# A spacer instruction on the POOL queue of a mixture-of-experts kernel: its operation changed from add to pow

## The chip, the cores and the metric

The kernel runs on one core of a Trainium2 chip. A core has TensorE (PE in the profile), VectorE (DVE), ScalarE (ACT), GpSimd (POOL) and SyncE (SP, which here only issues transfers), each with its own instruction queue; they meet through semaphores. The metric is the device time of one execution of the whole kernel in microseconds; lower is better.

## The reference

Six layers run one after the other on x, a float32 array of 4 x 1024 tokens of 128 values, each layer adding its result to x:

```
x = x + 0.5 * moe_gelu(layernorm(x));    x = x + state_space(layernorm(x));   x = x + 0.5 * moe_gelu(layernorm(x))
x = x + 0.5 * moe_swiglu(layernorm(x));  x = x + rwkv(layernorm(x));          x = x + 0.5 * moe_swiglu(layernorm(x))

moe_gelu:    logits = (x @ gate_w + gate_b) / 0.9; the best 2 of 8 experts per token, softmax over the two
             expert e: gelu(x @ w1[e] + b1[e]) @ w2[e] + b2[e]    (128 -> 512 -> 128); a layer norm on the weighted sum
moe_swiglu:  probs = softmax(x @ wg.T); the best 2 of 8 experts, their weights made to sum to one
             expert e: (silu(x @ w1[e].T) * (x @ w3[e].T)) @ w2[e].T   (128 -> 256 -> 128)
```

The two other layers are a linear recurrence with gates (state_space) and a linear attention with a state for each of 16 heads (rwkv). The change lies in the mixture layers only.

## The kernel before

x stays in SBUF as 32 groups of 128 tokens. Three calls of `mixture` (line 309) compute the four mixture layers: one for the first gelu layer ("gelu0" here), one for the second gelu layer and the swiglu layer behind it ("gelu1"), one for the last swiglu layer ("swiglu1"). In the trace the tiles of the first two calls both begin with `gelu_`, those of the third with `swiglu_`.

A mixture layer computes only the chosen experts. The 32 groups are cut into four parts (4, 12, 12 and 4 groups in gelu0; 4, 12, 8, 8 and then 8, 12, 8, 4 in gelu1; 8, 12, 8, 4 in swiglu1), so that the routing of one part runs beside the expert products of another. For each part p:

- `power(p)` (line 1156, POOL) computes the reciprocal deviations of the layer norm, `normalise(p)` on DVE applies them, PE transposes the tokens (`turn_tokens`) and computes the logits, and DVE (`route`, `places`, `table`) works out the slots of every token (`index`).
- `send(p)` (line 1180, POOL) scatters the normalised tokens into `slots_x` in DRAM, sorted by expert: two indirect transfers for each group of 128 tokens.
- The products run over tiles of 128 slots, four tiles (BODY) to an iteration; there are 23 iterations in gelu0 and in swiglu1, 46 in gelu1. SP, in program order, fills four weight buffers for the next iteration (line 507) and loads four tiles of tokens two iterations ahead (`load`, line 499). At the first load that touches part p it waits at lines 518 and 519 until every transfer of `send(p)` has landed. In gelu0 part 1 is first touched by load 3; in gelu1 part 1 by load 3, part 5 by load 28 and part 6 by load 36; in swiglu1 part 1 by load 5. PE transposes a loaded half set (`turn_set`, line 597, matmuls at line 602), multiplies by the first weights (line 611) and then by the second (line 622). ACT and DVE evict, and ACT stores results to `slots_y`.
- `fetch(p, q)` (line 1193, POOL) gathers the results of four groups back from `slots_y`: two times four indirect transfers. ACT (`scale_lower`) and DVE (`combine`, `norm`, `finish`) weigh and add them to x; `final_power` on POOL gives the last norm's reciprocal deviations of the gelu layers.

All of POOL's work stands in one hand-written order from line 1213 on; POOL executes it strictly in that order. Where DVE, ACT and PE do their routing work is written in tables by iteration (`beside`).

Between runs of RUN = 4 indirect transfers POOL calls `rest()` (line 1172). In every place but a few of the gelu calls, where it does a piece of useful work instead (`shift`, line 1166, eight times a call), `rest` executes one small instruction that writes a tile nobody reads (`pause`, 128 x 4) and waits for its own completion. `send(0)` has no rest, and neither have the last fetches of a call.

Of the kernel before, what the change touches and what calls it, by code (L numbers as in the profile page):

```python
# [9 lines left out]
ALU = mybir.AluOpType  # L10
# [7 lines left out]
SUB = TILE // P  # L18
# [290 lines left out]
def mixture(nc, name, kinds, x, res, ident, slots_x, slots_y, spare, begun=None, prefetch=(), block_diag=None, out=None, start=None):  # L309
# [38 lines left out]
    with ExitStack() as ctx:  # L348
# [58 lines left out]
        pause = L.sb("pause", [P, SUB])  # L407
# [747 lines left out]
        def _(pool):  # L1155
# [8 lines left out]
            rests, shifts = Steps(pool, rested, 0), Steps(pool, shifted, 0)  # L1164

            def shift():

                xt = x[:, shifts.n * SUB:(shifts.n + 1) * SUB, :]
                shifts.step(pool.tensor_tensor(xt, xt, res["post_b"][:, :].rearrange("p (a d) -> p a d", a=1).broadcast_to([P, SUB, D]), ALU.add))
                shifts.settle()  # L1170

            def rest(shifting=False):

                if gelu and shifting and shifts.n < GROUPS // SUB:
                    shift()
                    return
                rests.step(pool.tensor_tensor(pause[:, :], res["ones"][:, 0:SUB], res["neg_half"][:, 0:SUB], ALU.add))
                rests.settle()

            def send(p, groups=None):  # L1180

                pool.wait_ge(index_ready, p + 1)
                if begun:
                    pool.wait_ge(begun[f"slots_zeroed{p}"], 16)
                for g in groups or range(PART_GROUPS[p]):
                    for k in range(TOP):
                        n = g * TOP + k
                        if p and n and n % RUN == 0:
                            rest(shifting=p == PARTS - 1)
                        pool.indirect_dma_start(slots_x[:, :], bass.IndirectOffsetOnAxis(index[p][:, k, g:g + 1], 0),  # L1190
                                                tokens[p][:, g, :], None).then_inc(sent[p], 16)

            def fetch(p, q, beside_products=True, choices=range(TOP)):

                for k in choices:
                    for g in range(q * SUB, (q + 1) * SUB):
                        if beside_products and g % RUN == 0:
                            rest(shifting=p == 1)
                        pool.indirect_dma_start(back[p][k][:, g, :], None, slots_y[0:(SLOT0[p] + PART_TILES[p]) * P, :],  # L1199
                                                bass.IndirectOffsetOnAxis(index[p][:, k, g:g + 1], 0)).then_inc(came[p][q][k], 16)  # L1200
# [738 lines left out]
```

## Time and profile before

| what | value |
|---|---|
| median of 3 runs | 1342.27 us (1337.6 to 1343.6) |
| time of the profiled execution | 1342.27 us |
| its span, first to last instruction | 1340.5 us |
| PE busy | 1015.1 us (76%), mean granted clock 0.895 |
| DVE, ACT, POOL busy | 764.6, 559.9, 753.4 us (57, 42, 56%) |
| chain that ended last, by engine | PE 5%, DMA 4%, DVE 2%, issue 2%, POOL 2% (the page follows it back to 1111 us only) |

The chain covers only the last call, so it can't be read for the whole kernel; the calls gelu0 (about 10 to 290 us) and gelu1 (about 380 to 847 us) are read from the time-ordered rows of each engine. "Idle before" is the time for which an engine stood still ahead of an instruction, and the arrow names what ended it. "issue" means that the engine waited for nothing that the profile shows. PEclk 1.00 is 2.4 GHz and 0.50 is 1.2 GHz.

### The profile page before, as it was taken

To read this page: it belongs to the slowest core of one execution; us is meant where nothing else is said; L and a number is where in the kernel's file an instruction comes from. 1 tells how busy PE (TensorE), PEld (TensorE's weight loads), DVE (VectorE), ACT (ScalarE), POOL (GpSimd) and SP (SyncE) were. 2 spreads that over 40 slices of the span, in tenths; PEclk is the share of its full clock that TensorE was granted. 3 is DMA by queue.
4 is the path that set the end of the run, shared out by engine and by line. 5 is a ranking of instruction groups with operands and counts; after the bars stand their busy time and mean duration, and the time that the engine had idled before them with its cause. 6 is when DMAs were issued, how large, how long until landed. Compare 5 with 4: busy or idle time off the path is not lost. (4 is left out here: it accounts for less than half of the span.)

```text
span 1340.5 us, 28236 instructions
## 1 busy us (share of the span) xinstructions
PE 1015.1 (76%) x6835; PEld 848.7 (63%) x6836; DVE 764.6 (57%) x2839; ACT 559.9 (42%) x1653; POOL 753.4 (56%) x802
## 2 busy tenths in 40 slices
PE   2599998716757699997778586299879875598892
PEld 2599897712347699997778586134343434588882
DVE  4533335458685244664658344469977977465542
ACT  0256666537514366763333133252255131233441
POOL 2657483641036555775767675265626643776555
PEclk9899999958868799998989698599989995799996
DMA  7958687500004466764676486000000000588884
GB/s 225 292 187 261 222 257 236 170 20 0 0 12 170 160 226 232 236 218 144 217 227 222 149 269 192 12 0 0 1 0 0 0 0 15 181 266 266 262 272 138
DMA packets 198793, 199.71 MB, mean 149 GB/s; under 512 B 22213, under 2 KB 140311, under 8 KB 198679
## 3 DMA queue, kind: packets, MB, share of 16 engines
q1 hardware_dynamic: 123138, 136.22, 30.0%
q0 software_dynamic: 16384, 33.59, 8.8%
q10 hardware_dynamic: 59156, 28.57, 7.5%
q8 instruction: 48, 0.79, 0.2%
q14 instruction: 67, 0.54, 0.1%
HBM read 52.44 MB, written 49.02 MB: 76 GB/s over the span
## 5 line engine op out<-in xcount | busy, mean ns | idle before, releaser
L611 PE MATMUL gelu_hb<-gelu_xsT,gelu_weights 128*128 128x128 f32 x2208 | 306.2, 284 | 7.7 <-issue 7.5
L611 PEld LDWEIGHTS gelu_hb<-gelu_xsT,gelu_weights 128*128 128x128 f32 x2208 | 281.9, 200 | 8.6 <-issue 7.9
L708 ACT ACTIVATE gelu_hid<-gelu_hb,gelu_weights 128x128 f32<-128x128 f32 x736 | 209.8, 370 | 128.2 <-PE gelu_hb L611 116.7
L1190 POOL DMA_INDIRECT slots_x<-gelu_xn,gelu_index x176 | 172.7, 981 | 109.1 <-DVE gelu_index L921 58.8
L622 PE MATMUL gelu_ob<-w,gelu_hid 128*128 x1472 | 198.3, 279 | 0.1
L622 PEld LDWEIGHTS gelu_ob<-w,gelu_hid 128*128 128x128 f32 x1472 | 183.0, 196 | 0.4 <-issue 0.3
L961 DVE TENSOR_TENSOR gelu_ys<-gelu_ob,bias 128x128 f32<-128x128 f32 x184 | 51.4, 290 | 214.0 <-PE gelu_ob L622 203.0
L602 PE MATMUL gelu_turn<-ident,gelu_xs 128*128 128x128 f32 x276 | 58.7, 296 | 67.5 <-DMA gelu_xs<-slots_x 61.3
L1850 POOL TENSOR_TENSOR rwkv_tw<-rwkv_tw,rwkv_qr 128x512 f32<-128x512 f32 x64 | 79.5, 1274 | 52.8 <-DVE rwkv_tw L1809 43.9
L611 PE MATMUL swiglu_hb<-swiglu_xsT,swiglu_weights 128*128 128x128 f32 x736 | 99.2, 279 | 0.4 <-DMA swiglu_weights<-s 0.4
L701 ACT COPY gelu_xsT<-gelu_turn 128x256 f32<-128x256 f32 x138 | 51.7, 374 | 110.9 <-PE gelu_turn L602 108.7
L611 PEld LDWEIGHTS swiglu_hb<-swiglu_xsT,swiglu_weights 128*128 128x128 f32 x736 | 91.0, 195 | 1.2 <-issue 0.9
L952 DVE TENSOR_TENSOR gelu_hid<-gelu_sil,gelu_hb 128x256 f32<-128x256 f32 x92 | 38.1, 419 | 83.8 <-ACT gelu_sil L712 56.7
L602 PEld LDWEIGHTS gelu_turn<-ident,gelu_xs 128*128 128x128 f32 x276 | 33.5, 149 | 78.1 <-DMA gelu_xs<-slots_x 63.9
L1199 POOL DMA_INDIRECT raw_s<-slots_y,gelu_index x72 | 70.1, 973 | 21.7 <-issue 16.8
L952 DVE TENSOR_TENSOR swiglu_hid<-swiglu_sil,swiglu_hb 128x256 f32<-128x256 f32 x92 | 38.5, 419 | 76.2 <-ACT swiglu_sil L712 42.2
L1190 POOL DMA_INDIRECT slots_x<-swiglu_xn,swiglu_index x64 | 62.7, 980 | 31.5 <-issue 15.8
L1809 DVE TENSOR_TENSOR_SCAN rwkv_tw<-rwkv_qd,rwkv_carry,rwkv_bank_a 128x512 f32<-128x512 f32 x64 | 76.7, 1265 | 0.0
L1158 POOL TENSOR_TENSOR gelu_rstd<-gelu_ve,neg_half 128x4 f32<-128x4 f32 (+2 forms) x12 | 19.9, 1655 | 85.3 <-DVE gelu_ve L826 85.1
L712 ACT ACTIVATE gelu_sil<-gelu_hb 128x256 f32<-128x256 f32 x92 | 35.1, 382 | 70.9 <-PE gelu_hb L611 60.8
L712 ACT ACTIVATE swiglu_sil<-swiglu_hb 128x256 f32<-128x256 f32 x92 | 35.2, 382 | 69.0 <-PE swiglu_hb L611 66.8
L622 PE MATMUL gelu_ob<-s,gelu_hid 128*128 x368 | 58.7, 284 | 6.8 <-DVE gelu_hid L952 6.0
(375 smaller groups left out, 1994.2 us busy)
## 6 DMA issues: line engine op xcount, KB each, us to landing
gelu_weights<-w SPq DMA_DIRECT2D x184, 258.0 KB
gelu_weights<-s SPq DMA_DIRECT2D x92, 256.0 KB
swiglu_weights<-s SPq DMA_DIRECT2D x92, 256.0 KB
gelu_xs<-slots_x SPq DMA_DIRECT2D x69, 256.0 KB
slots_y<-gelu_ys ACTq DMA_DIRECT2D x138, 128.0 KB
swiglu_xs<-slots_x SPq DMA_DIRECT2D x23, 256.0 KB
slots_y<-swiglu_ys ACTq DMA_DIRECT2D x46, 128.0 KB
slots_x<-zeros SPq DMA_DIRECT2D x2, 1984.0 KB, 13.0
```

The costliest lines, as they stand in the source:

```text
L602: last = pe.transpose(turn[:, j * P:(j + 1) * P], xs[:, odd * BODY + half * SET + j, :], ident[:, :])
L611: last = pe.matmul(hb[j][:, c * P:(c + 1) * P], weights[:, j, c * P:(c + 1) * P], xsT[j // SET][:, j % SET, :], start=True, stop=True)
L622: last = pe.matmul(o, hid[:, r, c * P:(c + 1) * P], w2[:, bass.ds(e, 1), c, :].rearrange("p a d -> p (a d)"), start=c == 0, stop=c == CH[k ...
L701: act.copy(xsT[half][:, :, :], turn[:, 0:SET * P].rearrange("p (j d) -> p j d", j=SET)).then_inc(set_ready, 1)
L708: last = act.activation(hid[:, j % RING, c * P:(c + 1) * P], hb[j][:, c * P:(c + 1) * P], ACT.Gelu, bias=weights[:, j, FF + c:FF + c + 1])
L712: act.activation(sil[:, j, :], hb[j][:, 0:FI], ACT.Silu).then_inc(sil_ready, 1)
L952: dve.tensor_tensor(hid[:, j % RING, 0:FI], sil[:, j, :], hb[j][:, FI:2 * FI], ALU.mult).then_inc(hid_ready, 1)
L961: dve.tensor_tensor(y, o, res["bias"][:, bass.ds(es[n] * D, D)], ALU.add).then_inc(y_done, 1)
L1190: pool.indirect_dma_start(slots_x[:, :], bass.IndirectOffsetOnAxis(index[p][:, k, g:g + 1], 0), tokens[p][:, g, :], None).then_inc(sent[p] ...
L1199: pool.indirect_dma_start(back[p][k][:, g, :], None, slots_y[0:(SLOT0[p] + PART_TILES[p]) * P, :], bass.IndirectOffsetOnAxis(index[p][:, k ...
L1809: dve.tensor_tensor_scan(tw[b][:, j % 2, 1:TILE + 1], q["d"][b][:, :], bank_a[b][:, :], carry[b][:, j:j + 1], ALU.mult, ALU.add).then_inc( ...
L1850: pool.tensor_tensor(T(b, 2), tw[b][:, j % 2, 0:TILE], q["r"][b][:, :], ALU.mult).then_inc(S["m_done"], 1)
```

## The change

The spacer instruction of `rest` raises a column of ones to the power -0.5 instead of adding -0.5 to it. The tile, its shape, the two inputs, the semaphore and the wait are the same, and the tile is still read by nobody. No instruction is added, removed or moved on any engine.

```
@@ -1174,7 +1174,7 @@
                 if gelu and shifting and shifts.n < GROUPS // SUB:
                     shift()
                     return
-                rests.step(pool.tensor_tensor(pause[:, :], res["ones"][:, 0:SUB], res["neg_half"][:, 0:SUB], ALU.add))
+                rests.step(pool.tensor_tensor(pause[:, :], res["ones"][:, 0:SUB], res["neg_half"][:, 0:SUB], ALU.pow))
                 rests.settle()
```

## Rows read from the trace of the kernel before

**Rows 1.** POOL's groups by line, shapes apart: busy us, mean ns | idle before, releasers

```profile
L1177 POOL TENSOR_TENSOR gelu_pause<-ones,neg_half 128x4 f32<-128x4 f32 x60 | 12.8, 214 | 23.3 <-DMA slots_y<-gelu_ys 22.4
...
L1158 POOL TENSOR_TENSOR gelu_rstd<-gelu_ve,neg_half 128x12 f32<-128x12 f32 x4 | 9.1, 2287 | 14.4 <-DVE gelu_ve L826 14.4
...
L1162 POOL TENSOR_TENSOR gelu_e<-e_temp,gelu_diff 128x4 f32<-128x4 f32 x3 | 3.1, 1044 | 0.1
...
L1177 POOL TENSOR_TENSOR swiglu_pause<-ones,neg_half 128x4 f32<-128x4 f32 x21 | 4.4, 209 | 18.2 <-DMA slots_y<-swiglu_ys 17.9
L1158 POOL TENSOR_TENSOR gelu_rstd<-gelu_ve,neg_half 128x4 f32<-128x4 f32 x4 | 4.1, 1024 | 66.0 <-DVE gelu_ve L826 66.0
```

**Rows 2.** Waits of SP's queue, whole run: us in total, times, longest us

```profile
SPq L523 <- DMA slots_x<-gelu_xn,gelu_index: 42.2, 4, 19.5
```

**Rows 3.** POOL in order of time, end of send(1) in gelu1: start us, us

```profile
437.22 0.21 POOL L1177 TENSOR_TENSOR gelu_pause<-ones,neg_half 128x4 f32<-128x4 f32 x1
...
441.54 0.96 POOL L1190 DMA_INDIRECT slots_x<-gelu_xn,gelu_index  x1 [0.31 <-issue]
```

**Rows 4.** SP in order of time, the first load of a part (five of them)

```profile
79.51 0.39 SPq L499 DMA_DIRECT2D gelu_xs<-slots_x  x1
...
443.86 0.39 SPq L499 DMA_DIRECT2D gelu_xs<-slots_x  x1
...
672.88 0.41 SPq L499 DMA_DIRECT2D gelu_xs<-slots_x  x1
...
753.07 0.41 SPq L499 DMA_DIRECT2D gelu_xs<-slots_x  x1
...
1185.15 0.41 SPq L499 DMA_DIRECT2D swiglu_xs<-slots_x  x1
```

**Rows 5.** PE in order of time, its first instruction behind such a load or wait

```profile
84.85 0.38 PE L602 MATMUL gelu_turn<-ident,gelu_xs 128*128 128x128 f32 x2
...
446.76 0.69 PE L602 MATMUL gelu_turn<-ident,gelu_xs 128*128 128x128 f32 x2 [12.65 <-DMA gelu_xs<-slots_x]
...
610.93 1.11 PE L578 MATMUL gelu_side<-ident,gelu_xn 128*128 128x128 f32 x4 [6.78 <-DVE gelu_xn L833]
...
755.97 0.69 PE L602 MATMUL gelu_turn<-ident,gelu_xs 128*128 128x128 f32 x2 [13.42 <-DMA gelu_xs<-slots_x]
...
1188.34 0.38 PE L602 MATMUL swiglu_turn<-ident,swiglu_xs 128*128 128x128 f32 x2
```

**Rows 6.** POOL in order of time, where a stretch of its queue ends or begins

```profile
166.63 1.27 POOL L1169 TENSOR_TENSOR x<-x,post_b 128x512 f32<-128x512 f32 x1 [15.65 <-DMA slots_y<-gelu_ys]
...
270.77 1.03 POOL L1199 DMA_INDIRECT gelu_back_small<-slots_y,gelu_index  x1 [0.19 <-issue]
...
578.59 0.19 POOL L1177 TENSOR_TENSOR gelu_pause<-ones,neg_half 128x4 f32<-128x4 f32 x1 [1.89 <-DMA slots_y<-gelu_ys]
...
607.42 2.31 POOL L1158 TENSOR_TENSOR gelu_rstd<-gelu_ve,neg_half 128x12 f32<-128x12 f32 x1
...
693.88 0.94 POOL L1199 DMA_INDIRECT gelu_back_small<-slots_y,gelu_index  x1 [0.30 <-issue]
...
834.30 0.95 POOL L1199 DMA_INDIRECT gelu_back_small<-slots_y,gelu_index  x1 [0.30 <-issue]
...
1320.39 0.94 POOL L1199 DMA_INDIRECT swiglu_back_small<-slots_y,swiglu_index  x1 [0.97 <-DMA slots_y<-swiglu_ys]
1329.34 0.94 POOL L1199 DMA_INDIRECT swiglu_back_small<-slots_y,swiglu_index  x1 [0.30 <-issue]
```

**Rows 7.** DVE in order of time, combine(3, 1) of gelu1

```profile
697.90 1.13 DVE L997 SCALAR_TENSOR_TENSOR raw_s<-gelu_back_small,gelu_own,raw_s 128x128 f32<-128x128 f32 x4
```

**Rows 8.** DVE in order of time, the last combine of swiglu1

```profile
1331.83 1.14 DVE L997 SCALAR_TENSOR_TENSOR swiglu_back_small<-swiglu_back_small,swiglu_own 128x128 f32<-128x128 f32 x4 [8.60 <-DMA swiglu_back_small<-slots_y,swiglu_index]
```

**Rows 9.** Window behind a stop: length, PE, PEld, DVE, ACT, POOL busy, PEclk, DMA, GB/s

```profile
446.70:452.00 5.30, 5.24 (x25) 5.24 (x26) 0.00 (x0) 1.58 (x5) 0.71 (x1) 0.50 0.48 172
```

**Rows 10.** The page's costliest groups, the first products of the last call

```profile
L611 PE MATMUL swiglu_hb<-swiglu_xsT,swiglu_weights 128*128 128x128 f32 x736 | 99.2, 279 | 0.4 <-DMA swiglu_weights<-s 0.4
```

More of the change, by code:

```diff
@@ L1176, in rest @@
                     return
-                rests.step(pool.tensor_tensor(pause[:, :], res["ones"][:, 0:SUB], res["neg_half"][:, 0:SUB], ALU.add))
+                rests.step(pool.tensor_tensor(pause[:, :], res["ones"][:, 0:SUB], res["neg_half"][:, 0:SUB], ALU.pow))
                 rests.settle()
```

## The prediction

> **What bounds the kernel now.** I read the page first: no engine is above 76% of the span, so the time is set by hand-overs, and the question is at which of them the POOL queue is the one that comes last. Then I read POOL's groups by line, for what the pause costs and what a pow costs; then the waits of SP's queue, which tell where token loads wait for POOL; and last the time-ordered rows of POOL, SP, PE and DVE around each such place.
>
> The pause is executed 81 times, 60 in the gelu calls and 21 in the last call, at 214 and 209 ns [rows 1]. It is strictly in POOL's order, and the next indirect transfer starts only when it has completed: the pause at 437.22 is followed by four gathers or scatters at about 1.27 us each, the last one starting at 441.54 [rows 3]. So a longer pause delays everything behind it on POOL by its full increase, until POOL comes to a wait in which it stood idle anyway.
>
> SP's queue waits 42.2 us at line 523 for the scatters of POOL, in four waits, the longest of 19.5 us [rows 2]. (The program's wait for POOL is at line 518; the profile puts the stop down to the instruction behind the last wait.) PE then stands still for its tokens: 12.65 us at 446.76 and 13.42 us at 755.97 [rows 5]. There, POOL is the bound and its pauses lie on the path.
>
> **The change part by part.** Nothing moves; one instruction takes longer, 81 times. Its new duration isn't in the trace for these very inputs, but pow of the same shape is: 1024 ns for the layer norm's reciprocal deviations (base near one, the same exponent column), 1044 ns for the gates (base e^(1/0.9)) [rows 1]. Two different sets of inputs cost the same, so I take the cost to be independent of data: 1.04 us against 0.21 us, +0.83 us a pause. The bound from above is the same row; from below it is zero, if a base of exactly one were as cheap as an add. I take the row of pow.
>
 The pow rows speak against it: from 4 to 12 columns pow grows from 1024 to 2287 ns, 158 ns a column [rows 1]. So this rule is a rival with a small chance only.
>
> If all 81 lay on the path, it would be 81 x 0.83 = 67 us. I went through POOL's queue from wait to wait; a stretch counts only where what it ends in is late for somebody, and less the slack there.
>
> 1. gelu0, send(1), 5 pauses (24 transfers, one rest after every fourth): +4.15 us at the token load of 79.51 [rows 4]. PE used these tokens at 84.85 without a stop [rows 5]. Where PE was waiting for such a load it went on 2.9 us after its issue (443.86 to 446.76 [rows 4, 5]), so the tokens were there at 82.4 and 2.4 us are slack. +1.7.
> 2. gelu0, fetch(2), 4 pauses, then twelve, then eight transfers without one. The last fetch begins at 270.77 straight behind (0.19 us, issue [rows 6]), and the layer's end follows from it. +3.3.
> 3. gelu1, send(1), 5 pauses. The load at 443.86 starts 2.3 us after the last scatter (441.54 [rows 3]) and PE stands still for it. All of it: +4.15.
> 4. gelu1, power(5) at 607.42: POOL gets to it late, since behind the wait that ended at 578.59 there are 4 pauses in its queue [rows 6]; DVE's normalise(5) and PE's transposes wait for it, PE 6.78 us [rows 5]. +3.3. The two pauses before 578.59 go into its idle time of 1.89 us.
> 5. gelu1, send(5), 5 pauses, the load at 672.88 [rows 4], again with PE stopped. +4.15.
> 6. gelu1, from the fetches of part 3 to send(6). The fetches have 4 pauses (+3.3); their last transfer starts at 693.88 [rows 6] and lands, as the last one of the run does, 2.5 us after its start (1329.34 to 1331.83 [rows 6, 8]), at 696.4. DVE takes it at 697.90 [rows 7], slack 1.5, so DVE comes to the statistics of part 6 by 1.8 us later. From there POOL has 7 pauses (4 in fetch(4), 3 in send(6)) up to the end of send(6), 5.8 us, and the load at 753.07 and PE wait for it (13.42 us). +7.6.
> 7. gelu1, last fetches, 2 pauses, POOL busy through to the last one (834.30, 0.30 us, issue [rows 6]). +1.65.
> 8. swiglu1, send(1), 5 pauses: +4.15 at the load of 1185.15; PE used the tokens at 1188.34, 0.3 us after they could be there (1185.15 + 2.9) [rows 4, 5]. +3.8.
> 9. swiglu1, fetch(2), 2 pauses, 1.65, less the 0.97 us that POOL stood idle at 1320.39 for a store, of which 0.3 is the usual issue gap [rows 6]: +1.0.
>
> These hold 43 pauses. The sum is 1.7 + 3.3 + 4.15 + 3.3 + 4.15 + 7.6 + 1.65 + 3.8 + 1.0 = 30.65 us. The other 38 pauses are covered: each stretch that holds them ends in a wait of POOL for an index from DVE or a store of results which is longer than what they add. The longest such wait is 15.65 us (it covers the 7 pauses of send(2) and fetch(0) in gelu0), the shortest is the 1.89 us above [rows 6]. If that cover were gone, each would cost 0.83 us. Between two of the nine places PE is the bound and works without a gap, so I expect no stop to be won back.
>
> The profiled execution took 1342.27 us, which is the median of the runs shown too. 1342.3 + 30.7 = 1373 us.
>
> One cost is left out of the sum. Behind the stop that ended at 446.76 PE's granted clock was 0.50, the 1.2 GHz level, for the next 5.3 us [rows 9]; its two transposes there took 0.69 us against 0.38 at full clock [rows 5]. The stops that only grow longer pay this already. At three places (1, 6 and 8) PE would stop for 2 to 4 us where it now runs through. If each of these brought the low clock for as long, half of 5.3 us would be lost, 2.65 us each, 8 us in all. Stops of that length are not in the rows, so zero and 8 us are the two ends, and I take zero.
>
> **The rivals.**
> - *A pow of exactly one is short.* A base of one may take an early exit. For it: no row has just this input. Against it: the first layer norm's variances are near one and the row for that exponent is no cheaper than the other. A pause of 0.2 to 0.4 us would cost at most 0.2 x 43 = 9 us, and at nearly no increase, as by the skill's rule too, the time is 1342 to 1348.
> - *The stops are won back.* SP loads two iterations ahead, and the waits of the layers overlap, so that a delay at one place might be absorbed at the next. For it: SP's first load of a part isn't the last thing that PE needs. Against it: PE's idle of 12.65 and 13.42 us directly behind. Only places 2, 7 and 9, the ends of the calls, would then be left for certain: 3.3 + 1.65 + 1.0 = 6 us, 1348.
> - *Everything is serial.* If the covers failed, 67 us: 1409. Against it are POOL's waits.
> - *The longer pause makes it faster.* Its place would be the DMA engines: with four scatters or gathers per 6.1 us instead of per 5.3, the weight loads on SP's queue would be through earlier. The Trainium skill, page DMA: Bandwidth & Descriptors, section SWDGE vs HWDGE vs iDMA, says that software-made and hardware-made descriptors feed different queues in a DMA engine, between which it goes round-robin, so fewer gathers do leave turns to the weights. The price by the profile: in the last call's 23 iterations PE waited 0.4 us for weights [rows 10], in all 92 at that rate 1.6 us; that is all such a gain could take away. It decides only if the nine places cost less than 1.6 us together, and ends at 1341, or somewhat below if the evictions on DVE gain too.
>
> **How the numbers follow.** The forecast mechanism, with all or most of the nine places, has 0.78: 1373. Its own range is 1358 (four of the nine places half absorbed) to 1387 (low clock behind the new stops, 8 us, and seven covers gone, 6 us). Everything serial 0.04: 1409. A short pow 0.09 and stops won back 0.05: 1342 to 1349. Faster through the DMA engines 0.04. Half a per cent is 6.7 us, about what a measurement of this kernel can tell from no change. So slower by more than that 0.82, within it 0.14, faster 0.04. The range that leaves out about 2 in 10 is 1354 to 1388.
>
> **What would show it.** In the profile after, line 1177 stands at about 1.04 us x81, 84 us of POOL instead of 17; if it is at 0.2 to 0.4 us, the first step was wrong. SP's waits at line 523 grow from 42 us by about 4 for each of the loads named; PE's stops in front of line 602 at loads 3 and 36 of gelu1 read 17 and 20 us or more. POOL's waits for indices and stores get shorter, its issue gaps stay. The call gelu0 ends some 5 us later, gelu1 some 26 us later, and the two layers between keep their length. If a stop at a later load shrinks by what an earlier one grew, the sum is wrong by that.

## The result, and the profile of the changed kernel

| | before | after |
|---|---|---|
| median of the timed runs | 1342.52 us (1337.6 to 1343.6) | 1374.45 us (1371.82 to 1377.14) |
| ratio, 95% interval | | 1.0239 [1.0215, 1.0262] |
| the profiled execution: time, span | 1342.27, 1340.5 us | 1379.39, 1377.6 us |
| mean granted PE clock | 0.895 | 0.887 |

The change costs 2.4%, +31.9 us between the medians (29 to 35 us by the interval); the forecast was +30.7. The profiled execution of the changed kernel was 5 us above the median of its timed runs, so its trace shows some 37 us, and what it shows at single places is read beside a second trace of the same kernel further down.

POOL's groups by line, after (busy us, mean ns | idle before), beside [rows 1]:

```profile
L1177 POOL TENSOR_TENSOR gelu_pause<-ones,neg_half 128x4 f32<-128x4 f32 x60 | 62.8, 1046 | 13.1 <-DMA slots_y<-gelu_ys 12.1
...
L1177 POOL TENSOR_TENSOR swiglu_pause<-ones,neg_half 128x4 f32<-128x4 f32 x21 | 22.4, 1068 | 13.1 <-DMA slots_y<-swiglu_ys 12.7
```

A spacer takes 1.05 us instead of 0.21, on the row of pow that the prediction took. POOL's idle time ahead of spacers, 23.3 and 18.2 us before, is 13.1 and 13.1: this is where a part of the covered spacers went.

The waits of SP's queue, after (us in total, times, longest), beside [rows 2]:

```profile
SPq L523 <- DMA slots_x<-gelu_xn,gelu_index: 63.3, 4, 25.7
...
SPq L523 <- DMA slots_x<-swiglu_xn,swiglu_index: 4.8, 1, 4.8
```

42.2 us became 63.3, and the last call has a wait of 4.8 us. The first load of a part, SP in order of time, after (start us, us), beside [rows 4]:

```profile
83.11 0.39 SPq L499 DMA_DIRECT2D gelu_xs<-slots_x  x1
...
453.49 0.39 SPq L499 DMA_DIRECT2D gelu_xs<-slots_x  x1
...
690.53 0.41 SPq L499 DMA_DIRECT2D gelu_xs<-slots_x  x1
...
780.66 0.40 SPq L499 DMA_DIRECT2D gelu_xs<-slots_x  x1
...
1217.46 0.41 SPq L499 DMA_DIRECT2D swiglu_xs<-slots_x  x1
```

They are later than before by 3.6, 9.6, 17.7, 27.6 and 32.3 us: the loss arrives in steps, at the places named. PE behind them, after (in brackets the stop ahead of the instruction), beside [rows 5]:

```profile
86.00 0.44 PE L602 MATMUL gelu_turn<-ident,gelu_xs 128*128 128x128 f32 x2 [3.29 <-DMA gelu_xs<-slots_x]
...
456.35 0.69 PE L602 MATMUL gelu_turn<-ident,gelu_xs 128*128 128x128 f32 x2 [16.34 <-DMA gelu_xs<-slots_x]
...
624.30 1.12 PE L578 MATMUL gelu_side<-ident,gelu_xn 128*128 128x128 f32 x4 [9.93 <-DVE gelu_xn L833]
...
693.36 0.69 PE L602 MATMUL gelu_turn<-ident,gelu_xs 128*128 128x128 f32 x2 [12.29 <-DMA gelu_xs<-slots_x]
...
783.43 0.69 PE L602 MATMUL gelu_turn<-ident,gelu_xs 128*128 128x128 f32 x2 [17.92 <-DMA gelu_xs<-slots_x]
...
1220.35 0.69 PE L602 MATMUL swiglu_turn<-ident,swiglu_xs 128*128 128x128 f32 x2 [3.87 <-DMA swiglu_xs<-slots_x]
```

The stops of 12.65, 6.78 and 13.42 us grew to 16.3, 9.9 and 17.9. For the load of 672.88 (place 5) PE's row of before is

```profile
675.78 0.69 PE L602 MATMUL gelu_turn<-ident,gelu_xs 128*128 128x128 f32 x2 [7.66 <-DMA gelu_xs<-slots_x]
```

so that stop grew from 7.66 to 12.29 us. At 86.00 and 1220.35 stand stops of 3.3 and 3.9 us where PE ran through. These two matter below, since a lower clock follows them: the transposes at 1220.35 take 0.69 us instead of 0.38, and behind 86.00 the clock falls within a microsecond.

**The places, one by one.** There are 92 token loads on SP, in the same order in every kernel. Subtracting the start of each in the profiled execution of before from its start in another kernel's gives how late that kernel is at that point; the table has the increase of this number (median over a few loads) at each place. "drift" adds up the stretches between places. Place 6 is split at load 32 of gelu1: 6a is what the fetches of part 3 delay, 6b is fetch(4) and send(6). "back" is what is won back behind 6b until the call ends. Place 9 lies behind the last load: there it is the difference of the spans less that at the last load. (Since each step is a median over a few loads, a row adds up to the difference of the spans only within about 1 us; in pow12 the last load alone is 6 us later than the loads before it, which no column holds.)

```
 us             1     2     3     4     5    6a    6b  back     7     8   drift
predicted     1.7   3.3  4.15   3.3  4.15   1.8   5.8   0    1.65   3.8   0
after         3.5   3.9   4.6   3.8   4.0   3.9   6.0  -1.6   1.6   4.9  -0.8
after_again   3.0   3.7   4.3   1.0   3.9   3.5   5.9  -2.7   3.5   5.1  -4.7
exposed43     1.9   3.6   4.4   3.6   4.0   3.3   6.0  -0.6   1.6   4.8  -3.7
wideadd508    2.1   3.7   2.8   5.5   3.9   4.7   5.6  -1.8   1.8   5.3  -4.7
covered38     0.2   0.1   0.1   0.5   0.0   0.1   0.0  -0.6   1.3   0.0  -4.1
nopause      -0.7  -0.3  -1.1  -2.3  -1.7  -0.1  -1.7  -0.6  -1.0  -0.2  -5.8
fetch3       -1.4   0.0  -1.1   0.2   0.0   2.6   0.1  -1.6   2.5   0.0  -4.2
fetch3_first2 -0.2 -0.1  -0.7  -2.2   0.0   1.9   0.0  -0.5  -0.4  -0.1  -5.3
send6        -0.3   0.1   0.2  -1.3  -0.3  -0.1   6.1  -0.4  -0.5   0.0  -1.1
ends          0.3   3.1  -0.4  -2.1  -0.4   2.6  -0.1  -0.1   2.9  -0.1  -4.9
pow12        11.2   9.2   9.9   8.9  10.5   7.0  15.0  -1.5  11.2  10.0   3.8
```

One profiled execution stands behind each row, and the rows with nothing changed at a place show how far to trust them: mostly within 1 us, but 1.3 to 2.6 at places 1, 4, 6a and 7 in some of them. The negative drift is in nearly all rows, those without a slower spacer too, so the profiled execution of before was itself a few us slow in these stretches. Place 9 is 2.1 us in after, 1.9 in after_again and 1.1 in exposed43; predicted was 1.0.

### The profile page after: what moved, and what is told of

Read it like the earlier page. It is cut to its first block and busy times, and to the rows that moved or that the text cites. A ratio compares the mean times of both kernels' runs of the same rounds, so it can differ in the third digit from the quotient of the medians.

```text
span 1377.6 us, 28236 instructions
## 1 busy us (share of the span) xinstructions
PE 1024.3 (74%) x6835; PEld 859.0 (62%) x6836; DVE 767.7 (56%) x2839; ACT 559.8 (41%) x1653; POOL 824.5 (60%) x802
## 5 line engine op out<-in xcount | busy, mean ns | idle before, releaser
L611 PE MATMUL gelu_hb<-gelu_xsT,gelu_weights 128*128 128x128 f32 x2208 | 309.5, 286 | 6.8 <-issue 6.3
L611 PEld LDWEIGHTS gelu_hb<-gelu_xsT,gelu_weights 128*128 128x128 f32 x2208 | 284.9, 202 | 7.9 <-issue 6.9
L1177 POOL TENSOR_TENSOR gelu_pause<-ones,neg_half 128x4 f32<-128x4 f32 x60 | 62.8, 1046 | 13.1 <-DMA slots_y<-gelu_ys 12.1
L622 PE MATMUL gelu_ob<-s,gelu_hid 128*128 x368 | 59.8, 288 | 10.5 <-DVE gelu_hid L952 10.2
```

The source lines that it names most:

```text
L611: last = pe.matmul(hb[j][:, c * P:(c + 1) * P], weights[:, j, c * P:(c + 1) * P], xsT[j // SET][:, j % SET, :], start=True, stop=True)
L622: last = pe.matmul(o, hid[:, r, c * P:(c + 1) * P], w2[:, bass.ds(e, 1), c, :].rearrange("p a d -> p (a d)"), start=c == 0, stop=c == CH[k ...
```

## The experiments

Times with their own kernel before, which ran on the same chip in the same call (1338.9 to 1339.4 us; the first comparison gave 1342.5). The last column is the ratio less one times that median.

| kernel | spacers | median us | ratio [95%] | against before, us |
|---|---|---|---|---|
| exposed43 | pow at the 43 counted | 1374.96 | 1.0287 [1.0258, 1.0317] | +38 [35, 42] |
| covered38 | pow at the other 38 | 1337.23 | 0.9986 [0.9964, 1.0009] | -2 [-5, +1] |
| after_again | the change again | 1373.62 | 1.0261 [1.0242, 1.0280] | +35 [32, 38] |
| wideadd | add, 128x484 | 1371.0 | 1.0257 [1.0226, 1.0287] | +34 [30, 38] |
| wideadd508 | add, 128x508 | 1372.88 | 1.0261 [1.0239, 1.0283] | +35 [32, 38] |
| fetch3 | pow at 4 in fetch(3) | 1341.93 | 1.0024 [1.0008, 1.0041] | +3.2 [1.1, 5.5] |
| fetch3_first2 | pow at the first 2 of these | 1341.48 | 1.0015 [0.9993, 1.0037] | +2.0 [-0.9, 5.0] |
| send6 | pow at 7 up to send(6) | 1343.86 | 1.0038 [1.0018, 1.0057] | +5.1 [2.4, 7.6] |
| ends | pow at 8, the calls' ends | 1345.08 | 1.0051 [1.0034, 1.0069] | +6.8 [4.6, 9.2] |
| pow12 | pow, 128x12, all 81 | 1444.68 | 1.0787 [1.0769, 1.0806] | +105 [103, 108] |
| nopause | none | 1331.96 | 0.9962 [0.9943, 0.9981] | -5.1 [-7.6, -2.5] |
| without43 | only the 38 | 1335.16 | 0.9963 [0.9948, 0.9978] | -5.0 [-7.0, -2.9] |

### Which spacers cost: the 43, or all 81

exposed43 and covered38 choose the operation by the spacer's number within its call (lines move down by 3 or 4). SLOW holds the 43 for one and the 38 for the other. Code is shown shortened: `0..4` stands for a list of numbers, and a row of dots for the arguments as they were.

```
+SLOW = {'gelu0': [0..4, 12..15], 'gelu1': [0..4, 12..15, 19..34, 42, 43], 'swiglu1': [0..4, 19, 20]}
-                rests.step(pool.tensor_tensor(pause[:, :], ..., ALU.add))
+                op = ALU.pow if rests.n in SLOW.get(name, ()) else ALU.add
+                rests.step(pool.tensor_tensor(pause[:, :], ..., op))
```

> Only the 43 pauses of the nine places of the prediction are pow, the other 38 stay add. Theory (delay of POOL at the nine places only): the whole difference, 1342.5 + 31 = 1373 us, within 3 us of the changed kernel's 1374.5. Rival A (every longer pause costs its share, wherever it stands): 43/81 of the 31.9 us, 17 us, 1359 us. Rival B (the covers are partly gone, since the delays of several stretches add up): between the two, 1362 to 1369.

> Only the 38 pauses that the prediction called covered are pow. Theory: POOL's waits absorb them, 1342 to 1344 us, no change that can be measured. Rival A (each costs its share): 38/81 of 31.9 us, 15 us, 1357 us. Rival B (some covers too short, above all the three pauses of send(2) in the last call, which stand ahead of power(3) behind a wait of 2.99 us): 1345 to 1350.

The 43 cost all of it, +38 us, and the 38 nothing that can be measured. The waits of SP's queue in exposed43:

```profile
SPq L526 <- DMA slots_x<-gelu_xn,gelu_index: 62.4, 4, 25.7
...
SPq L526 <- DMA slots_x<-swiglu_xn,swiglu_index: 5.5, 1, 5.5
```

and in covered38:

```profile
SPq L526 <- DMA slots_x<-gelu_xn,gelu_index: 43.4, 4, 19.7
...
SPq L526 <- DMA slots_x<-swiglu_xn,swiglu_index: 0.4, 1, 0.4
```

The first reads as after does, the second as before does (42.2 us, and 0.5 us in the last call). So the count of 43, and with it the covers, is shown for this size of spacer.

### Is it the duration, or something about pow

The spacer stays an add and gets so many columns that it takes as long as the pow; its two inputs are one column each, read again for every element:

```
-        pause = L.sb("pause", [P, SUB])
+        pause = L.sb("pause", [P, WIDTH_OF_PAUSE])
-                rests.step(pool.tensor_tensor(pause[:, :], res["ones"][:, 0:SUB], res["neg_half"][:, 0:SUB], ALU.add))
+                wide = [P, WIDTH_OF_PAUSE]
+                rests.step(pool.tensor_tensor(pause[:, :], res["ones"][:, 0:1].broadcast_to(wide), res["neg_half"][:, 0:1].broadcast_to(wide), ALU.add))
```

> All 81 pauses stay adds, but of 128 x 484 instead of 128 x 4, which by the rows of before (214 ns at 4 columns, about 1084 ns for an add at 512) should last about 1.04 us, as the pow does. Theory (only the duration of the pause matters): 1373 to 1376 us, the changed kernel's time. Rival (something particular to pow, such as a switch of code ahead of or behind it that no row shows, costs extra): the wide add is faster than the changed kernel by over 3 us. Rival the other way (a wide instruction disturbs DVE by reading and writing more): slower than the changed kernel by over 3 us.

> All 81 pauses are adds of 128 x 508. The add of 484 columns lasted 999 and 1016 ns where pow lasts 1046 and 1068, and its kernel took 1371.0 us. 24 columns more should bring it to the pow's duration. Theory (duration alone counts): 43 x 0.045 us = 2 us more than 1371, 1373 us, within 3 us of the changed kernel on the same chip. Rival (pow has a cost of its own behind its duration): 4 us or more below the changed kernel.

> The changed kernel once more, so that it stands beside the others of this study on one chip. Theory: 1373 to 1377 us. With 43 exposed pauses alone at 1375.0 us against 1338.85 us before, the whole change should be within 3 us of that; if the 38 covered pauses cost something on top of the exposed ones, it is 1378 us or more.

At 484 columns the add took 999 and 1016 ns, a little short of the pow, and its kernel's median was 3.4 us below that of the change (1374.45), just past the mark of 3 us that was set for a cost particular to pow. By duration alone 43 spacers that are some 0.05 us shorter explain 2 us of it, so the width was set to 508. POOL's group in wideadd508:

```profile
L1181 POOL TENSOR_TENSOR gelu_pause<-ones,neg_half 128x508 f32<-128x508 f32 x60 | 62.5, 1042 | 14.4 <-DMA slots_y<-gelu_ys 13.5
```

and of after_again, the changed kernel once more:

```profile
L1177 POOL TENSOR_TENSOR gelu_pause<-ones,neg_half 128x4 f32<-128x4 f32 x60 | 63.2, 1053 | 12.0 <-DMA slots_y<-gelu_ys 11.0
```

Within 1%, and the ratios are equal, 1.0261 both. So the duration accounts for the whole loss, to within the intervals of some 3 us. A smaller cost of pow's own is not excluded, the less so as the wide add also slows instructions of VectorE (last section).

The two kernels also give the price of each operation by size: the add grows from 214 ns at 4 columns to 1042 at 508, 1.6 ns a column; pow by 158 ns a column. The Trainium skill, page GPSIMD Engine Reference, section 3.1, counts about 2.6 cycles an element for a `tensor_tensor`. The wide adds here fit a cost of that order; a column of pow costs a hundred times as much as one of theirs.

### Place 6a, the step that was sized too small

The prediction gave the fetches of part 3 only 1.8 us; the table has 3.3 to 4.7. fetch3 makes only their four spacers slow, send6 the seven behind them:

```
+SLOW = {'gelu1': [24, 25, 26, 27]}        (fetch3)
+SLOW = {'gelu1': [28, ..., 34]}           (send6)
+SLOW = {'gelu1': [24, 25]}                (fetch3_first2)
```

> Pow only in the 4 pauses of fetch(3, 0) and fetch(3, 1) of the gelu1 call (the first half of place 6). The prediction's sizing (last transfer lands 2.5 us after its start, slack 1.5 us): the loads from 32 on come 1.8 us later than before. New theory (under load the gathers land about 4.4 us after their start, so that already combine(3, 0), after two pauses, has no slack and DVE stops before both combines): 3.3 to 3.9 us later, and DVE shows a wait for the landing in front of combine(3, 0). Total time before + 2 or + 4 us; the trace's offsets tell more than the total.

> Pow only in the 7 pauses of fetch(4) and send(6) of the gelu1 call (the second half of place 6). All theories: the load at 753.07 comes 5.8 us later, PE's stop grows by as much. Theory (nothing is won back): total + 5.8 us. Rival (PE's pace behind the stop wins a part back, as the offsets of the changed kernel suggest, which fall by 1.6 us from load 36 to load 45): total + 4 us.

Both traces show their step clean: 2.6 us from load 32 on in fetch3 and nothing at load 36; in send6 nothing at 32 and 6.1 us at 36, where PE's stop, 13.42 us before, is (PE, send6):

```profile
759.74 0.69 PE L605 MATMUL gelu_turn<-ident,gelu_xs 128*128 128x128 f32 x2 [17.57 <-DMA gelu_xs<-slots_x]
```

The sum of the two, 8.7 us at the loads, is more than the 7.6 predicted, and it is 6a that is too large. Where does it come from? POOL, DVE and PE in the profile of after, in order of time. First the last gather that combine(3, 0) needs:

```profile
702.72 0.94 POOL L1199 DMA_INDIRECT gelu_back_small<-slots_y,gelu_index  x1 [0.30 <-issue]
```

then combine(3, 0) and combine(3, 1) on DVE:

```profile
707.10 1.15 DVE L997 SCALAR_TENSOR_TENSOR raw_s<-gelu_back_small,gelu_own,raw_s 128x128 f32<-128x128 f32 x4 [1.66 <-DMA gelu_back_small<-slots_y,gelu_index]
...
719.45 1.13 DVE L997 SCALAR_TENSOR_TENSOR raw_s<-gelu_back_small,gelu_own,raw_s 128x128 f32<-128x128 f32 x4
```

and PE between them:

```profile
708.36 0.44 PE L602 MATMUL gelu_turn<-ident,gelu_xs 128*128 128x128 f32 x2 [1.03 <-DMA gelu_xs<-slots_x]
...
711.48 1.16 PE L622 MATMUL gelu_ob<-s,gelu_hid 128*128 x4 [1.78 <-DVE gelu_hid L952]
...
713.37 0.69 PE L602 MATMUL gelu_turn<-ident,gelu_xs 128*128 128x128 f32 x2 [0.73 <-issue]
```

The same two rows before:

```profile
683.35 0.94 POOL L1199 DMA_INDIRECT gelu_back_small<-slots_y,gelu_index  x1 [0.30 <-issue]
...
687.80 1.14 DVE L997 SCALAR_TENSOR_TENSOR raw_s<-gelu_back_small,gelu_own,raw_s 128x128 f32<-128x128 f32 x4
```

The prediction watched combine(3, 1), with 1.5 us of slack. But combine(3, 0), ten us earlier, had next to none: before, 4.45 us passed from the start of the last gather to it without a wait, and after, the data was usable only 4.4 us behind that start (702.72 to 707.10), so DVE stops for 1.66 us. PE stops three times in short succession: 1.03 us for a token load, 1.78 us for DVE's eviction, and 0.73 us; before, it stopped twice there, for 1.5 and 0.5 us. Then its clock falls. combine(3, 1) itself (719.45) waits for no gather at all: it is 21.55 us later than in [rows 7], of which 17.65 were there before place 6 and 3.9 are new. The clock in the stretches of 2 us behind it, after (length, busy us and count of PE, PEld, DVE, ACT, POOL, then PEclk, DMA share, GB/s):

```profile
708.00:710.00 2.00, 1.33 (x10) 1.14 (x10) 1.90 (x12) 0.37 (x1) 1.67 (x3) 1.00 0.85 286
710.00:712.00 2.00, 0.52 (x2) 0.53 (x3) 1.81 (x7) 0.06 (x1) 1.72 (x2) 0.89 0.76 271
712.00:714.00 2.00, 1.26 (x6) 0.97 (x6) 0.80 (x2) 0.32 (x1) 1.39 (x3) 0.50 0.61 183
714.00:716.00 2.00, 2.00 (x12) 2.00 (x11) 0.00 (x0) 0.57 (x2) 1.70 (x2) 0.50 0.40 115
716.00:718.00 2.00, 2.00 (x11) 2.00 (x11) 0.42 (x1) 1.46 (x5) 1.06 (x2) 0.50 0.55 169
718.00:720.00 2.00, 2.00 (x18) 2.00 (x18) 1.23 (x5) 0.59 (x2) 0.00 (x0) 0.90 0.25 96
```

A PEclk of 0.89 over 2 us means 0.44 us at the 1.2 GHz level, and so on: 6.8 us in all, with 11 or 12 matmuls in 2 us, where a full window of fetch3_first2 below has 19. At most half of the 6.8 us, 3.4 us, is lost. Before, the same stretch had 1.00 throughout. So there were two candidates for the excess, the early combine and the clock. fetch3_first2 slows only the two spacers ahead of and between combine(3, 0)'s gathers:

> Only two spacers are a pow: the one before and the one in the middle of fetch(3, 0) in gelu1 (numbers 24 and 25 of that call); all 79 others stay an add. This asks which of the two halves of fetch(3) delays part 6, and by what. Theory A (the prediction's step 6, first half): only the arrival of the last gathers at combine(3, 1) counts; two spacers move them by 1.66 us against a slack of 1.5 us, so the token loads from number 32 on are late by 0.2 us, DVE doesn't stop at combine(3, 0), and PE's clock stays 1.00 there as in the kernel before. Theory B: the loss begins at combine(3, 0): its gathers come 1.66 us later and have next to no slack, DVE stops there for about 1 us, PE stops behind it several times for about 3 us in all, and then runs for about 3 to 6 us at a granted clock of 0.50, so that DVE comes to combine(3, 1) late without waiting for its gathers. By B nearly all of what four spacers did (loads late by 2.6 us in the profile, +2.5 us in time) is there with these two: loads from 32 on late by 2 to 2.6 us, time +1.7 to +2.6 us over the kernel before. Under 0.8 us at the loads speaks for A, over 1.8 us for B.

DVE in fetch3_first2:

```profile
681.73 1.14 DVE L1000 SCALAR_TENSOR_TENSOR raw_s<-gelu_back_small,gelu_own,raw_s 128x128 f32<-128x128 f32 x4 [1.33 <-DMA gelu_back_small<-slots_y,gelu_index]
...
691.97 1.13 DVE L1000 SCALAR_TENSOR_TENSOR raw_s<-gelu_back_small,gelu_own,raw_s 128x128 f32<-128x128 f32 x4
```

and its clock behind the stop:

```profile
684.00:686.00 2.00, 0.99 (x9) 0.80 (x8) 1.97 (x10) 0.37 (x1) 1.70 (x2) 1.00 0.87 308
686.00:688.00 2.00, 0.89 (x6) 0.71 (x6) 1.18 (x4) 0.38 (x1) 1.39 (x3) 1.00 0.80 226
688.00:690.00 2.00, 2.00 (x19) 1.98 (x19) 0.35 (x1) 1.04 (x3) 1.80 (x2) 1.00 0.75 229
```

The loads from 32 on are 1.9 us late, above the 0.2 of theory A and, by its own mark of 1.8, for B. Taken alone this is weak: the same kernel is 2.2 us early at place 4, and ends, with no slower spacer here, shows the like (-2.1, then +2.6). The rows of the trace say more. The last gather starts at 677.17 and its data is used at 681.73, 4.56 us later. Without the 1.66 us of the two spacers it would have been usable at 680.07, and DVE, which came at 680.40, would not have stopped; it stopped for 1.33 us. So combine(3, 0) matters. But B's second half fell: the clock stayed at 1.00, though PE stopped three times here too (1.2, 1.2 and 0.9 us), and DVE reached combine(3, 1) with little more delay than that. In fetch3, with two spacers more, the clock did fall:

```profile
688.00:690.00 2.00, 1.29 (x6) 1.29 (x7) 0.76 (x2) 0.44 (x2) 1.46 (x2) 0.57 0.73 224
690.00:692.00 2.00, 2.00 (x13) 2.00 (x12) 0.42 (x1) 0.75 (x3) 1.63 (x2) 0.58 0.41 118
```

How the stop and the clock share the loss can be read from DVE alone, as the time from combine(3, 0) to combine(3, 1) (us; "data" is from the start of the last gather to combine(3, 0), an upper bound on the landing where DVE did not stop):

```
                data   stop at    combine(3, 0)   low clock    step 6a
                      (3, 0)     to (3, 1)                  of the table
before          4.45    0          10.10            0           -
covered38       4.63    0          10.04            0          0.1
nopause         4.71    0          10.10            0         -0.1
without43       5.36   0.79        10.05            0           -
send6           4.19   0.60        10.11            0         -0.1
fetch3_first2   4.56   1.33        10.24            0          1.9
ends            5.72   2.25        11.33           3.4         2.6
fetch3          3.93   1.09        11.46           3.4         2.6
exposed43       3.92   1.21        12.19           6.8         3.3
after_again     4.10   1.39        12.17           6.8         3.5
after           4.38   1.66        12.35           6.8         3.9
wideadd508      4.98   0.79        12.69           6.8         4.7
wideadd         4.37    0          13.24           6.8          -
```

With full clock the way between the combines takes 10.0 to 10.2 us in all six kernels, whether DVE stopped or not; with 3.4 us of low clock it takes 11.3 to 11.5, with 6.8 us 12.2 to 12.4, and 12.7 and 13.2 where wide adds slow DVE as well. In after, after_again, exposed43 and fetch3 the stop and this lengthening add up to the step within 0.2 us: 1.7 + 2.2, 1.4 + 2.1, 1.2 + 2.1 and 1.1 + 1.4. So in the changed kernel less than half of the loss at 6a is the late gather, and more than half is what follows it while the clock is low. (In wideadd508 the two make 3.4 us of 4.7, and in wideadd the clock fell with no stop of DVE at combine(3, 0), so a late gather isn't the only way to it.) The timed difference of fetch3_first2, +2.0 [-0.9, +5.0], is too small to add to it.

A warning stands in the trace of ends (next section), where no spacer near place 6 was touched. Its last gather ahead of combine(3, 0) on POOL, and the combine on DVE:

```profile
680.56 0.94 POOL L1203 DMA_INDIRECT gelu_back_small<-slots_y,gelu_index  x1 [0.30 <-issue]
...
686.28 1.14 DVE L1000 SCALAR_TENSOR_TENSOR raw_s<-gelu_back_small,gelu_own,raw_s 128x128 f32<-128x128 f32 x4 [2.25 <-DMA gelu_back_small<-slots_y,gelu_index]
```

DVE stopped here for 2.25 us, the clock was low for 3.4 us behind it, and the loads from 32 on were late by 2.6 us, with no slower spacer at all. Of the stop 1.3 us are data that took 5.7 us instead of 4.45. The other 1.0 us is DVE itself, which was 3.8 us earlier than in before, with POOL only 2.8 us earlier: a gain at place 4 that is lost again. In send6 and without43 DVE stopped there too (0.6 and 0.8 us), with no loss at load 32. So a late combine(3, 0) is passed on whatever made it late; but a step of this size at 6a can come by itself, and what the spacers add there is less sure than the single traces look. The timed runs of fetch3, +3.2 [1.1, 5.5] us, give it a size that doesn't rest on one trace, and don't exclude the 1.8 of the prediction. Those of send6, +5.1 [2.4, 7.6] us, fit its 5.8 and don't exclude the rival's 4.

### The ends of the calls

Eight spacers (places 2, 7 and 9) on pow: SLOW = {'gelu0': [12..15], 'gelu1': [42, 43], 'swiglu1': [19, 20]}.

> Pow only in the 8 pauses of the three places at the ends of the calls (places 2, 7 and 9). Theory: POOL is busy through to the end of each call there, nothing behind could win it back: 3.3 + 1.65 + 1.0 = 6 us, 1345.4 us. Rival (the last stores land later than POOL gets to its last fetch in most executions, so the pauses go into that wait): 1340 to 1342 us.

+6.8 [4.6, 9.2] us by the ratio; the prediction's terms for these places add up to 6.0. The rival by which only these would be left is excluded by the size of the whole, 32 to 35 us.

### How far the covers reach

All 81 spacers are a pow of 12 columns:

```
-        pause = L.sb("pause", [P, SUB])
+        pause = L.sb("pause", [P, MOST])
-                rests.step(pool.tensor_tensor(pause[:, :], res["ones"][:, 0:SUB], res["neg_half"][:, 0:SUB], ALU.add))
+                rests.step(pool.tensor_tensor(pause[:, :], res["ones"][:, 0:MOST], res["neg_half"][:, 0:MOST], ALU.pow))
```

> All 81 pauses are pow of 128 x 12 instead of 128 x 4, 2.29 us by the rows of before, +2.08 us a pause, 2.5 times the increase of the change. Rival (pure proportion to the changed kernel's 34 us): 1339.4 + 85 = 1425 us. Theory (waits cover only what they are long): the nine places have their slack used up once only, so they give 43 x 2.08 = 89 us less 5 us of slack and less 1.5 times the 5 us that are won back, and some covers now break: 5 pauses cost 10.4 us behind a wait of 8.65 us, 2 cost 4.2 behind 1.89, 6 cost 12.5 behind 9.90 us, and send(2) of the last call. Another 5 to 10 us: 1425 to 1435 us. If it is well below 1420 us, more is won back than the theory has.

+105 us, 1444.7 us, above the 1425 to 1435 that were expected. 43 spacers at 2.09 us more each (2304 less 214 ns) are 90 us; 81 would be 169. So some covers broke, or low clock was added. POOL's group and idle in pow12:

```profile
L1177 POOL TENSOR_TENSOR gelu_pause<-ones,neg_half 128x12 f32<-128x12 f32 x60 | 138.2, 2304 | 9.5 <-DMA slots_y<-gelu_ys 8.4
```

and the longest of DVE's waits for gathered results, which in before's trace are 4.1 us in one for the first of the two and 2.5 us in one for the second:

```profile
DVE gelu_xn L997 <- DMA gelu_xn<-slots_y,gelu_index: 27.7, 4, 8.5
...
DVE raw_s L997 <- DMA raw_s<-slots_y,gelu_index: 12.2, 3, 5.9
```

Fetches that came in time now come late for DVE's combines, so covers did break. In the table, place 7 has 11.2 us for two spacers (4.2 at 2.09 us each) and place 1 has 11.2 for five (10.5, less the slack), and the drift between the places is +3.8 where the other kernels have -1 to -6; the mean clock fell to 0.866. How the excess of some 15 us divides between broken covers and clock isn't shown. A spacer count taken at one size holds only as far as the slack does.

### Are the spacers of any use

nopause returns from rest() in place of its two lines; without43 returns only for the 43 counted ones. Only tiles that nobody reads are left unwritten.

```
-                rests.step(pool.tensor_tensor(pause[:, :], ..., ALU.add))
-                rests.settle()
+                return
```

> No pauses at all: the 81 spacer instructions are left out, the eight useful ones of each gelu call stay. Theory (POOL's queue sets the nine places, in both directions): a pause takes 0.52 us from the end of one indirect transfer to the start of the next, without it 0.30 us, so 0.22 us less for each of 43, -9 us, 1333 us; perhaps less where another wait is close behind. Rival (the spacing lets other transfers through and removing it costs as much in weight loads and stores as it gains on POOL): 1340 to 1348 us.

> The 43 pauses of the nine places are left out, the other 38 stay as in the kernel before. Theory (only the nine places count, also downwards): 1339.4 - 7 = 1332.5 us, the time of the kernel with no pause at all (1332.0 us). Rival (the pauses serve other transfers by spacing the gathers, so that keeping the covered ones helps): 1329 us or less. Rival (the gain without pauses came from somewhere else): 1337 us or more.

Without any spacer the kernel takes 1332.0 us, 0.4% less than before and 42 us less than after: it beats both. 43 times 0.22 us, the gap behind each spacer included, should give 9 us; measured were 5.1 [2.5, 7.6] and 5.0 [2.9, 7.0]. Leaving out the other 38 as well changes nothing that can be told, as it should be for covered ones. Spacing the indirect transfers brings no gain in any of these runs. (The intervals leave room for 2 or 3 us either way.)

## Why the prediction was right, and where not

- **The price of a spacer**, +0.83 us: 1046 less 214 ns, right (in the last call 1068 less 209). A base of exactly one has no early exit, in 1053 ns again.
- **Which spacers count**: 43 and 38, shown by exposed43 and covered38.
- **Places 2, 3 and 5** (3.3, 4.15, 4.15): 3.6 to 3.9, 4.3 to 4.6 and 3.9 to 4.0 in after, after_again and exposed43. Place 4 (3.3) scatters between 1.0 and 3.8 in these, and by -2.2 to +0.5 in kernels that leave it alone; it can't be judged closer. Places 7 and 9 (1.65 and 1.0): 1.6, 3.5, 1.6 and 2.1, 1.9, 1.1, with the timed sum of 2, 7 and 9 in agreement.
- **Place 6, first half, was mis-sized**: 1.8 predicted, 3.3 to 3.9 in these three traces (by the timed fetch3 3.2, between 1.1 and 5.5). The failed step is the look at combine(3, 1) alone, and low clock taken as zero. The combine before it had next to no slack; DVE stopped there for 1.2 to 1.7 us in these traces, and the stretch behind it was 2.1 to 2.2 us longer at 6.8 us of low clock. The landing time of 2.5 us, read at the quiet end of the run, was short of the 3.9 to 5.7 us at combine(3, 0); at combine(3, 1) the one trace in which DVE waited, fetch3, has 2.9, near to it. The second half, 5.8 us, was 5.9 to 6.0 and alone 6.1 in send6.
- **The low clock, taken as zero, was a cost**, within the bounds given (0 to 8 us). Places 1 and 8 show it. The clock behind their new stops, after:

```profile
86.00:88.00 2.00, 2.00 (x13) 2.00 (x14) 0.00 (x0) 0.37 (x1) 0.05 (x1) 0.73 0.86 313
88.00:90.00 2.00, 2.00 (x12) 2.00 (x11) 0.00 (x0) 1.14 (x4) 0.00 (x0) 0.50 0.39 147
90.00:92.00 2.00, 2.00 (x18) 2.00 (x17) 0.97 (x4) 0.92 (x4) 0.00 (x0) 0.91 0.36 132
...
1220.00:1222.00 2.00, 1.65 (x8) 1.65 (x9) 0.72 (x5) 0.37 (x1) 1.47 (x2) 0.54 0.69 247
1222.00:1224.00 2.00, 2.00 (x13) 2.00 (x13) 0.73 (x2) 0.39 (x2) 1.68 (x3) 0.61 0.96 314
```

  Each has 3.4 us at the 1.2 GHz level, at most 1.7 us lost. At place 1 the prediction's 1.7 and this make 3.4, and the table has 3.5; in exposed43, where the stop there was 2.2 us and the clock stayed at 1.00, it has 1.9. But after_again has 3.0 without low clock, so that this agreement is partly luck. Place 8: 3.8 + 1.7 = 5.5 against 4.9 in the table; the low clock stood there in all four kernels with these spacers slow, which lost 4.8 to 5.3. With 2.2 us at 6a, the profiled execution of after lost up to 5.6 us so. At place 1 it isn't the same each time: after_again and wideadd508 had no low clock behind stops of 2.8 and 3.1 us, and wideadd had 3.4 us of it behind one of 2.45 us.
- **"No stop to be won back"** isn't quite so: 0.6 to 2.7 us return behind place 6. But fetch3, which is late by only 2.6 us there, and wideadd508 also show 1.6 and 1.8, and covered38 and nopause, not late at all, 0.6; how much is real can't be told from one profile of each.
- **The signs.** The spacers, the shorter idle time of POOL, and the calls came out as said: gelu1 begins 5.3 us late, the last call 27.4. SP's waits grew by 21.1 us for four loads and by 4.3 in the last call, five a load rather than four. PE's stops at loads 3 and 36 of gelu1 were to read 17 and 20 us or more, and read 16.3 and 17.9 (the second 17.6 in after_again, exposed43 and send6), so the first nearly held and the second failed. PE comes to that stop 23.0 us late itself (765.5 against 742.6) and goes on 27.5 us late. For 20 us nearly all of place 6 would have to lie in the stop; but 6a delays PE too, and so moves the start of the stop.
- **The sum.** 30.7 predicted; +32 [29, 35], +35 [32, 38] and, for the 43 alone, +38 [35, 42] measured. The mechanism accounts for nearly all, and the forecast lies inside the first interval and 2 to 4 us under the two others, on the side where the two terms were too small: place 6a by 1.5 to 2.1 us in the traces (its low clock included), the low clock elsewhere by up to 3.4.
- **The rivals.** The short pow fell with the first row. The serial case is far off (1409), though pow12 leans that way. The rival through the DMA engines found no support: the Trainium skill, page DMA: Bandwidth & Descriptors, section SWDGE vs HWDGE vs iDMA, has a DMA engine take turns between the queues of software-made and of hardware-made descriptors. PE waited 0.4 us for weights in the last call before and after alike and 0.5 us in nopause, and removing all spacing made the kernel faster.

What stays open: why without spacers only 5 us are gained rather than 9; how much of the low clock at 6a the spacers bring in most executions, since one trace without slower spacers has it too; why a stop brings low clock in one execution and not in another; and why before measured 1342.5 us in the first comparison and 1339 in the others.

## What to carry to other kernels

A filler instruction on a queue that others wait for is not free because nobody reads its result. Walk the queue from wait to wait: in each stretch that ends with somebody waiting it costs its full length, in each that ends in the queue's own idle time nothing, and this holds only while the slack lasts. For a chain of consumers check the slack of the first, not only of the last, with landing times read in the same busy stretch. A new stop can bring low clock behind it, and at place 6a this cost more than the stop. And ask of each spacer whether it buys anything; here the kernel is faster without.

## What the runs showed of the hardware that was not expected

- A power costs 158 ns a column on GpSimd and an add 1.6 ns, so that a power of 4 columns takes as long as an add of 508.
- Whether a short stop of PE brought the 1.2 GHz level was not a matter of its length alone. At place 1 stops of 3.3 us (after) and 2.45 us (wideadd) were followed by 3.4 us of it, stops of 2.2, 2.8 and 3.1 us in three other kernels by none. At place 6a three stops of 1.0, 1.8 and 0.7 us, with PE busy in between, were followed by 6.8 us of it in after, three of 0.4, 1.7 and 0.8 us by 3.4 us in fetch3, and three of 1.2, 1.2 and 0.9 us by none in fetch3_first2.
- Gathered data was usable 3.9 to 5.7 us after the start of its last transfer at combine(3, 0), in the nine traces of the table in which DVE waited for it, 2.9 us at combine(3, 1) in fetch3, and 2.5 us at the quiet end.
- The wide add on GpSimd slowed VectorE, which the pow of the same length did not: DVE was busy for 793.3 us in wideadd508 and 798.6 in wideadd, 764.6 before and 767.7 after. One of its groups in wideadd508:

```profile
L836 DVE TENSOR_SCALAR gelu_xn<-x,gelu_mv,gelu_rstd 128x128 f32<-128x128 f32 x88 | 26.8, 392 | 5.4 <-POOL gelu_rstd L1161 4.7 <-issue 0.7
```

  took 392 ns each (377 in wideadd), 356 in before and after. The Trainium skill, page GPSIMD Engine Reference, section 8, says that the two engines share their SBUF interfaces; this row agrees. It cost no time that could be measured.
